# Row maxima placed four heads at a time, 24 tiles ahead of the scores, in a fused feed-forward, attention and feed-forward kernel

## The chip, the cores and the metric

The kernel runs on one core of one Trainium2 chip. Its time is the device time of one execution in microseconds (us); before the change it was 1416.57 us, the median of three runs (1413.86 to 1420.42). A core has engines that work side by side, each on its own list of instructions, in order: PE (TensorE, matrix products and transposes), DVE (VectorE), ACT (ScalarE, also an issuer of DMAs), POOL (GpSimd) and SP (SyncE, which here only issues DMAs). They meet at semaphores. PE writes its products to PSUM, which has eight banks of 128 x 512 floats; DMAs move data between the on-chip SBUF and DRAM.

## The reference

```
x = x + 0.5 * ffn(layernorm(x))       # 8 experts, each token goes to its best two
x = x + attention(layernorm(x))       # 16 heads of width 16
x = x + 0.5 * ffn(layernorm(x))

attention(X):                         # X: 8 sequences of 512 tokens, 256 wide
    q, k, v = split(X @ W_qkv + b_qkv)
    p   = softmax(q @ k.T / sqrt(16)) # over the keys, for each head and sequence
    out = (p @ v) @ W_out + b_out
```

All values are float32. The softmax is computed with the exact maximum over the 512 keys for each query, as the reference does; it is this maximum that the change is about.

## The kernel before

The first feed-forward part takes the first third of the time, the attention the second, the second feed-forward part the last. The change touches only the attention.

The attention works in 16 units U = 0 to 15. Unit U is sequence b = U // 2 and half c = U % 2 of the heads, so eight heads. A unit has 32 steps s, and each step has one score tile: the keys of one block of 128 against all 512 queries of one head, the transpose of what a row softmax would take. On such a tile the maximum over keys cannot be subtracted by a per-row bias. So the kernel gets it first from another product, then hands it to the score product itself: the stack `qst`, which holds the queries of a pair of heads, has one more row for each head (rows 48 and 112) with the negated maximum of each query, and `kst` has a row of ones there. The score product then comes out with the maximum already subtracted.

Getting the maxima for a unit takes 32 tiles, four blocks of 128 queries for each of eight heads:

- `pe_max` (line 831): PE multiplies one block of queries with all 512 keys, into one of three PSUM banks that are used in turn (the ring).
- `dve_max` (line 857): DVE takes the maximum of each row and puts it into a column of `mx`.
- `pe_max_row` (line 840): once all columns are there, PE transposes `mx` into a ring bank.
- `act_max_row` (line 845): ACT copies it, negated, to `mT`, waits for its own copy, and issues two DMAs that put it into the two rows of `qst`.

`ring_free` (line 815) tells what PE waits for before it writes a ring bank: the reduction of the tile that was there three places ago (semaphore `max_reduced`), or ACT's copy where the transposed row was there. The row takes a place of the ring itself, the one behind the first two tiles of the next unit.

The order of work is written out by hand. `pe_unit`, `act_unit` and `dve_unit` (lines 1029, 1123, 1172) go through the 32 steps of a unit and put each further piece of work at a fixed step. In each step PE issues one maximum tile that is `LEAD` + 32 = 40 tiles ahead of the score, then the score tile of this step (`pe_score`, line 865), which waits for the exponential of two steps ago, as the scores have two banks. ACT takes the exponential (`act_exp`, line 876). At steps 10, 18 and 26, and at step 2 for the unit before, PE multiplies eight tiles of probabilities with V (`pe_pv`, line 883; 16 matmuls at once in the trace). Since the maxima are more than a unit ahead, a unit number -1 stands before unit 0: in it and in the loop ahead of it, 40 maximum tiles are made and no score. The last 40 steps in turn have no maximum tile.

The remaining work has its steps too. In an odd unit up to 11 the next sequence is prepared (`prepared`): its rows are normalised on ACT (`act_rows`, line 721, steps 8 and 9), transposed (L334) and multiplied with the weights (L738); from unit 3 on, odd units also route the tokens of a finished sequence to the experts (`routed`), mostly small DVE operations at steps 1 to 9. In even units V is computed (L745), the output projection is made (L939, steps 13 to 17) and, at step 31, the router's logits (L360). In every unit but the first, DVE normalises the heads of the unit before at step 8 (`dve_normalise`, line 910).

Ahead of unit 0, `sp_first` (line 957) has SP store the prepared q and k of the first two sequences to DRAM and load them back as stacks. Those of sequence 1 lie in the buffers of the probabilities until they are stored; hence ACT waits ahead of its first exponential for all four groups of stores (line 1129, semaphore `parts_stored`).

## Time and profile before

| | |
|---|---|
| median of 3 runs | 1416.57 us |
| the profiled execution | 1416.5 us, span 1414.7 us, mean granted clock 0.966 |
| PE busy | 1259.7 us (89%) |
| DVE busy | 763.6 us (54%) |
| ACT busy | 525.1 us (37%) |
| maximum products L837, x512 | 255.3 us busy |
| maximum reductions L862, x512 | 333.0 us busy |
| scores L873, x512 | 217.3 us busy |
| exponentials L880, x512 | 293.6 us busy |

The span runs from the first instruction to the last. The attention lies between about 438 and 1100 us of it; its first maximum tile starts at 465.88 us and its first score at 490.63 us. A PE that is shown as busy need not be at its peak, since its matmuls are pipelined. The granted clock is the share of 2.4 GHz that PE was allowed; 0.50 is 1.2 GHz.

### The profile page before, as it was taken

Reading aid. Unit: us, or ns where it says so; the run is one execution under the profiler, and the core shown is the slowest. Engines: PE = TensorE matmul, PEld = TensorE weight load, DVE = VectorE, ACT = ScalarE, POOL = GpSimd, SP = SyncE. Lnnn points to the kernel's source line nnn. Section 1 sums busy time; section 2 is a strip of 40 time slices with the busy share of each in tenths; the row PEclk is TensorE's granted clock in tenths of the full one; section 3 lists DMA queues with packets and bytes.
Section 4 is the critical chain, followed back from the end, with each engine's and each line's share of the span. In section 5 each row is a group of like instructions: output and inputs, shape, how many; then the busy total and the mean of one; then the engine's idle time right before and its main releaser. Section 6 shows DMA issues by size and latency. Waiting matters only on the chain.

```text
span 1414.7 us, 22863 instructions
## 1 busy us (share of the span) xinstructions
PE 1259.7 (89%) x5748; PEld 795.2 (56%) x5749; DVE 763.6 (54%) x2220; ACT 525.1 (37%) x1005; POOL 410.1 (29%) x328
## 2 busy tenths in 40 slices
PE   4545999999995999999999999999984699999997
PEld 4543766766663445555554555455433466766665
DVE  6672333333333876777767777778614333333333
ACT  3001222222211175665656565657651122222221
POOL 2776333333331100020303030302021333333333
PEclk9999999999997799999999999999987799999999
DMA  9833444344335845443435344543022334344343
GB/s 328 290 111 101 65 64 65 65 63 67 64 45 102 179 71 106 76 129 69 119 69 129 70 127 76 111 95 79 20 70 79 86 64 67 64 64 66 63 65 41
DMA packets 105526, 130.32 MB, mean 92 GB/s; under 512 B 16368, under 2 KB 78320, under 8 KB 105200
## 3 DMA queue, kind: packets, MB, share of 16 engines
q1 hardware_dynamic: 75968, 90.92, 27.1%
q0 software_dynamic: 27456, 36.46, 15.6%
q10 hardware_dynamic: 2032, 2.12, 0.9%
q8 instruction: 30, 0.49, 0.2%
q14 instruction: 40, 0.33, 0.1%
HBM read 67.45 MB, written 63.87 MB: 93 GB/s over the span
## 4 chain that ended last, share of the span: by engine, by line
PE 74%; DVE 8%; ACT 5%; issue 5%; POOL 5%; DMA 1%; ACTq 1%; SPq 0%; DVEq 0%; POOLq 0%
PE ps L587 18%; PE ps L605 17%; PE ps L873 7%; PE ps L837 7%; PE ps L893 6%; PE ps L596 4%; POOL xs_lists L457 4%; PE ps L738 4%; DVE mx L862 4%; PE ps L578 2%; ACT probs L880 2%; PE ps L939 2%; PE ps L745 2%; PE ps L360 2%; ACT w2s L724 1%
## 5 line engine op out<-in xcount | busy, mean ns | idle before, releaser
L862 DVE TENSOR_REDUCE mx<-ps 128x1 f32<-128x512 f32 x512 | 333.0, 683 | 130.1 <-PE ps L837 128.5
L880 ACT ACTIVATE probs<-ps 128x512 f32<-128x512 f32 x512 | 293.6, 602 | 209.0 <-PE ps L873 202.3
L587 PE MATMUL ps<-w1s,xT 128*128 x576 | 275.7, 602 | 0.3 <-issue 0.3
L605 PE MATMUL ps<-w2s,osb 128*128 x1152 | 272.2, 379 | 0.0
L837 PE MATMUL ps<-kst,qst 128*128 128x512 f32 x512 | 255.3, 509 | 9.0 <-DVE mx L862 5.7
L873 PE MATMUL ps<-qst,kst 128*128 128x512 f32 x512 | 217.3, 427 | 7.1 <-ACT probs L880 6.4
L605 PEld LDWEIGHTS ps<-w2s,osb 128*128 128x128 f32 x1152 | 207.8, 190 | 22.4
L632 DVE COPY osb<-ps 128x512 f32<-128x512 f32 x144 | 99.6, 692 | 212.1 <-PE ps L596 212.1
L673 POOL DMA_INDIRECT out<-attn,tidx x72 | 111.9, 1554 | 194.3 <-DMA out<-attn,tidx 177.6
L673 POOL DMA_INDIRECT x_after_ffn<-attn,tidx x72 | 111.5, 1548 | 183.7 <-DMA x_after_ffn<-attn,tidx 172.7
L618 ACT COPY xT<-ps 128x256 f32<-128x256 f32 x144 | 53.6, 372 | 290.9 <-PE ps L578 290.7
L623 ACT ACTIVATE parts<-ps 128x512 f32<-128x512 f32 x144 | 86.1, 598 | 203.1 <-PE ps L587 203.1
L328 POOL TENSOR_TENSOR rstd<-veps,mhalf 128x4 f32<-128x4 f32 x24 | 24.7, 1028 | 464.5 <-DVE veps L303 464.3
L642 DVE TENSOR_SCALAR attn<-ps,wrow 128x256 f32<-128x256 f32 x144 | 69.6, 484 | 153.5 <-PE ps L605 153.5
L837 PEld LDWEIGHTS ps<-kst,qst 128*128 128x128 f32 x512 | 100.0, 196 | 89.4 <-DVE mx L862 48.1
L587 PEld LDWEIGHTS ps<-w1s,xT 128*128 128x128 f32 x576 | 99.9, 193 | 71.7 <-issue 71.6
L873 PEld LDWEIGHTS ps<-qst,kst 128*128 128x128 f32 x512 | 97.7, 192 | 72.1 <-ACT probs L880 55.1
L893 PE MATMUL ps<-probs,vs 128*17 128x512 f32 x1024 | 125.3, 608 | 0.0
L596 PEld LDWEIGHTS ps<-ident,parts 128*128 128x128 f32 x576 | 72.0, 141 | 75.1 <-issue 74.9
L578 PE MATMUL ps<-ident,parts 128*128 128x128 f32 x288 | 56.6, 279 | 37.8 <-DMA parts<-xs_lists 37.8
L596 PE MATMUL ps<-ident,parts 128*128 128x128 f32 x576 | 86.4, 273 | 0.0
L457 POOL DMA_INDIRECT xs_lists<-w2s,slot x56 | 54.4, 971 | 87.0 <-DVE slot L447 60.2
(150 smaller groups left out, 1065.0 us busy)
## 6 DMA issues: line engine op xcount, KB each, us to landing
parts<-xs_lists SPq DMA_DIRECT2D x144, 130.0 KB, 2.1
qst<-qk_parts SPq DMA_DIRECT2D x96, 128.0 KB, 4.1
kst<-qk_parts SPq DMA_DIRECT2D x90, 128.0 KB, 5.4
qk_parts<-parts SPq DMA_DIRECT2D x28, 256.0 KB
qk_parts<-w2s SPq DMA_DIRECT2D x28, 256.0 KB
w2s<-in_L_ffn_W SPq DMA_DIRECT2D x13, 512.0 KB, 8.3
x<-in_L_attn_X SPq DMA_DIRECT2D x8, 512.0 KB, 5.1
w1s<-in_L_ffn_W SPq DMA_DIRECT2D x8, 512.0 KB, 8.1
```

The costliest lines, as they stand in the source:

```text
L457: nc.gpsimd.indirect_dma_start(out=xs_dram[:, :], out_offset=bass.IndirectOffsetOnAxis(ap=slots_of(r, b)[:, i, k:k + 1], axis=0), in_=xn[: ...
L587: mm = nc.tensor.matmul(ps[:, 2 + w, :], xsT[:, w, c * P:(c + 1) * P], w1s[:, ds(e, 1), c:c + 1, :].rearrange("p a b f -> p (a b f)"), sta ...
L596: mm = nc.tensor.transpose(ps[:, 4 + w, c * P:(c + 1) * P], hid[:, w, c * P:(c + 1) * P], ident[:])
L605: mm = nc.tensor.matmul(ps[:, 6 + w, 0:D], hidT[:, w, c * P:(c + 1) * P], w2s[:, ds(e, 1), c:c + 1, :].rearrange("p a b f -> p (a b f)"), ...
L623: nc.scalar.activation(hid[:, w, :], ps[:, 2 + w, :], ACT.Relu).then_inc(q.relu, 1)
L632: nc.vector.tensor_copy(hidT[:, w, :], ps[:, 4 + w, :]).then_inc(q.hT, 1)
L673: nc.gpsimd.indirect_dma_start(out=total[:, :], out_offset=bass.IndirectOffsetOnAxis(ap=tidx[:, j:j + 1], axis=0), in_=ysb[:, j % 4, :], i ...
L837: nc.tensor.matmul(ps[:, max_bank(U, s), :], qst[:, ubuf(U), pair, qt * P:(qt + 1) * P], kst[:, ubuf(U), 2 * pair + par, :], start=True, s ...
L862: nc.vector.tensor_reduce(mx[:, U % 2, col:col + 1], ps[:, max_bank(U, s), :], AXX, ALU.max).then_inc(s_red, 1)
L873: nc.tensor.matmul(ps[:, 4 + s % 2, :], kst[:, ubuf(U), 2 * pair + par, kt * P:(kt + 1) * P], qst[:, ubuf(U), pair, :], start=True, stop=T ...
L880: nc.scalar.activation(probs[:, (32 * U + s) % PSLOTS, :], ps[:, 4 + s % 2, :], ACT.Exp, scale=LOGIT_SCALE).then_inc(s_exp, 1)
L893: mm = nc.tensor.matmul(ps[32 * hh:32 * hh + VW, O_BANK, :], vs[:, vbuf(b), kt, h, :], probs[:, (32 * U + 4 * m + hh) % PSLOTS, :], start= ...
```

## The change

A group is now four heads, 16 tiles, instead of eight heads and 32. Group n = 2U + g is half g of unit U. Each unit so has two transposes, two copies and two pairs of DMAs instead of one; a DMA now carries 8 rows of 128 values instead of 16. The rows of group 2U + 1 are made at step 9 (PE) and 10 (ACT) of unit U itself and are needed at its step 16; those of the next unit's first group at steps 25 and 26, as the whole row was before. `LEAD` is now 24 in all, so unit -1 is gone: 24 maximum tiles are made ahead of the first score, and the last 24 steps have none. The stack of unit U + 1 is first read at step 8 of unit U.

```diff
-        LEAD = 8
+        LEAD = 24
...
+        def place(t):
+            return t if t < 2 else t + 1
+
         def ring_free(eng, h):
-            U, r = divmod(h - 3, 33)
+            n, r = divmod(h - 3, 17)
             if h < 3:
                 return
             if r == 2:
-                if U >= 1:
-                    eng.wait_ge(s_mev, U)
+                if n >= 1:
+                    eng.wait_ge(s_mev, n)
             else:
-                eng.wait_ge(s_red, 32 * U + (r if r < 2 else r - 1) + 1)
+                eng.wait_ge(s_red, 16 * n + (r if r < 2 else r - 1) + 1)
...
+        def pe_max_row(eng, n):
+            ring_free(eng, 17 * (n + 1) + 2)
+            eng.wait_ge(s_red, 16 * n + 16)
+            nc.tensor.transpose(ps[0:16, negated_bank(n), 0:P], mx[:, n % 2, :], ident[:]).then_inc(s_mtr, 1)
+
+        def act_max_row(eng, n):
+            U, g = divmod(n, 2)
+            eng.wait_ge(s_mtr, n + 1)
+            if n >= 1:
+                eng.wait_ge(s_mrow[1 - g], 32 * ((n - 1) // 2) + 32)
+            nc.scalar.activation(mT[:], ps[0:16, negated_bank(n), 0:P], ACT.Copy, scale=-1.0).then_inc(s_mev, 1)
+            eng.wait_ge(s_mev, n + 1)
             for par in range(2):
                 r = 64 * par + 3 * DH
-                eng.dma_start(qst[r:r + 1, ubuf(U), :, :].bitcast(F32), mT[16 * par:16 * par + 16, :].bitcast(F32)
-                              ).then_inc(s_mrow[c], 16)
+                eng.dma_start(qst[r:r + 1, ubuf(U), 2 * g:2 * g + 2, :].bitcast(F32), mT[8 * par:8 * par + 8, :].bitcast(F32)
+                              ).then_inc(s_mrow[g], 16)
...
         def pe_score(eng, U, s):
             b, c = divmod(U, 2)
-            if s == 0:
-                eng.wait_ge(s_mrow[c], 32 * b + 32)
+            if s % 16 == 0:
+                eng.wait_ge(s_mrow[s // 16], 32 * U + 32)
...
             for s in range(32):
-                V, t = divmod(32 * (U + 1) + s + LEAD, 32)
+                V, t = divmod(32 * U + s + LEAD, 32)
                 if V < NU:
                     pe_max(eng, V, t)
+                if s == 9:
+                    pe_max_row(eng, 2 * U + 1)
                 if s == 25 and U + 1 < NU:
-                    pe_max_row(eng, U + 1)
+                    pe_max_row(eng, 2 * U + 2)
...
+                if s == 10:
+                    act_max_row(eng, 2 * U + 1)
                 if U + 1 < NU and s == 26:
-                    act_max_row(eng, U + 1)
+                    act_max_row(eng, 2 * U + 2)
...
-        UNITS = range(-1, NU)
+        UNITS = range(NU)
...
             for t in range(LEAD):
                 pe_max(eng, 0, t)
+                if t == 17:
+                    pe_max_row(eng, 0)
```

The program's rows at three places show what moved. In the changed kernel the line numbers are a little higher: the maximum product is L841 (L837 before), its transpose L847 (L843), the score L878 (L873), the product with V L898 (L893), the exponential L885 (L880), the copy of the row L854 (L850) and its DMAs L858 (L854).

First PE, from the end of the preparation to the first scores. Before:

```order
L745 MATMUL ps<-wqkv,xT 128x256 x8
L837 MATMUL ps<-kst,qst 128x512 x34
L843 MATMUL ps<-ident,mx 32x128
L837 MATMUL ps<-kst,qst 128x512 x7
L873 MATMUL ps<-qst,kst 128x512
```

And with the change:

```order
L745 MATMUL ps<-wqkv,xT 128x256 x8
L841 MATMUL ps<-kst,qst 128x512 x18
L847 MATMUL ps<-ident,mx 16x128
L841 MATMUL ps<-kst,qst 128x512 x7
L878 MATMUL ps<-qst,kst 128x512
```

Sixteen maximum tiles fewer stand ahead of the first score; seven tiles still lie between the transpose and it.

Second PE at steps 7 to 10 of an odd unit that prepares and routes (`exps`: exponentials done; `max_reduced`: reductions done; L369 and L371 are the router's). Before:

```order
L837 MATMUL ps<-kst,qst 128x512 [waits max_reduced]
L873 MATMUL ps<-qst,kst 128x512 [waits exps]
L369 MATMUL ps<-both,upper 128x32 [waits r1_counts_ready]
L371 MATMUL ps<-cum,ones 128x32
L837 MATMUL ps<-kst,qst 128x512 [waits max_reduced]
L873 MATMUL ps<-qst,kst 128x512 [waits exps]
L837 MATMUL ps<-kst,qst 128x512 [waits max_reduced]
L873 MATMUL ps<-qst,kst 128x512 [waits exps]
L893 MATMUL ps<-probs,vs 17x512 [waits heads_copied,v_copied,exps]
```

And with the change:

```order
L841 MATMUL ps<-kst,qst 128x512 [waits max_reduced,stack_loaded0]
L878 MATMUL ps<-qst,kst 128x512 [waits exps]
L369 MATMUL ps<-both,upper 128x32 [waits r1_counts_ready]
L371 MATMUL ps<-cum,ones 128x32
L841 MATMUL ps<-kst,qst 128x512 [waits max_reduced]
L847 MATMUL ps<-ident,mx 16x128 [waits max_reduced]
L878 MATMUL ps<-qst,kst 128x512 [waits exps]
L841 MATMUL ps<-kst,qst 128x512 [waits max_reduced]
L878 MATMUL ps<-qst,kst 128x512 [waits exps]
L898 MATMUL ps<-probs,vs 17x512 [waits heads_copied,v_copied,exps]
```

The transpose has come in between the maximum tile and the score of step 9. It waits for the last reduction of its group, that of step 7, and since it takes a place of the ring, the maximum tile of step 10 now waits for the reduction of step 8 where it waited for that of step 7.

Third ACT, from its first wait for the stores through step 10 of unit 0 and on. Before:

```order
L850 ACTIVATE mT<-ps 32x128 [waits max_transposed]
L854 DMA qst<-mT 1x16x128 [waits max_negated]
L854 DMA qst<-mT 1x16x128
L880 ACTIVATE probs<-ps 128x512 [waits scores,parts_stored]
L880 ACTIVATE probs<-ps 128x512 [waits scores] x11
L880 ACTIVATE probs<-ps 128x512 [waits pv,scores] x9
```

And with the change:

```order
L854 ACTIVATE mT<-ps 16x128 [waits max_transposed]
L858 DMA qst<-mT 1x8x128 [waits max_negated]
L858 DMA qst<-mT 1x8x128
L885 ACTIVATE probs<-ps 128x512 [waits scores,parts_stored]
L885 ACTIVATE probs<-ps 128x512 [waits scores] x10
L854 ACTIVATE mT<-ps 16x128 [waits max_row_placed0,max_transposed]
L858 DMA qst<-mT 1x8x128 [waits max_negated]
L858 DMA qst<-mT 1x8x128
L885 ACTIVATE probs<-ps 128x512 [waits scores]
```

The first exponential waits for the stores in both kernels; behind the eleventh one ACT now has a copy and two DMAs more to issue.

## Rows read from the trace of the kernel before

**Rows 1.** PE's waits from 496 to 1022 us: waiter, releaser, total us, times, longest

```profile
PE ps L837 <- DVE mx L862: 5.1, 12, 0.9
PE ps L843 <- DVE mx L862: 1.1, 6, 0.2
```

**Rows 2.** Timeline ahead of unit 0: start us, us, engine, line, operation, idle before

```profile
466.39 20.50 DVE L862 TENSOR_REDUCE mx<-ps 128x1 f32<-128x512 f32 x34 [0.61 <-PE ps L837]
487.31 2.66 SPq L788 DMA_DIRECT2D qst<-qk_parts  x6
490.63 0.79 PE L873 MATMUL ps<-qst,kst 128*128 128x512 f32 x1
491.52 0.60 ACT L880 ACTIVATE probs<-ps 128x512 f32<-128x512 f32 x1 [5.00 <-PE ps L873]
494.87 4.16 ACT L880 ACTIVATE probs<-ps 128x512 f32<-128x512 f32 x7 [0.26 <-PE ps L873]
```

**Rows 3.** Timelines of PE and DVE, steps 7 to 10 of unit 10

```profile
864.01 1.27 DVE L862 TENSOR_REDUCE mx<-ps 128x1 f32<-128x512 f32 x2
864.07 0.40 PE L837 MATMUL ps<-kst,qst 128*128 128x512 f32 x1
864.80 0.45 PE L837 MATMUL ps<-kst,qst 128*128 128x512 f32 x1
865.21 0.24 DVE L915 RECIPROCAL rs<-ps 128x16 f32<-128x16 f32 x1
```

**Rows 4.** Timelines of PE, DVE and ACT, steps 6 to 15 of unit 11

```profile
901.28 1.29 DVE L862 TENSOR_REDUCE mx<-ps 128x1 f32<-128x512 f32 x2
902.62 0.50 PE L837 MATMUL ps<-kst,qst 128*128 128x512 f32 x1
903.33 0.68 DVE L862 TENSOR_REDUCE mx<-ps 128x1 f32<-128x512 f32 x1
905.96 1.06 ACT L880 ACTIVATE probs<-ps 128x512 f32<-128x512 f32 x2
908.78 0.60 ACT L729 COPY xT<-ps 128x512 f32<-128x512 f32 x1
909.53 1.10 PE L738 MATMUL ps<-xT,wqkv 128*128 128x512 f32 x2
```

**Rows 5.** Timelines of DVE, PE and ACT, steps 24 to 27 of unit 12

```profile
958.54 0.69 DVE L862 TENSOR_REDUCE mx<-ps 128x1 f32<-128x512 f32 x1
958.64 0.27 PE L843 MATMUL ps<-ident,mx 128*32 128x128 f32 x1 [0.19 <-DVE mx L862]
959.29 0.50 PE L837 MATMUL ps<-kst,qst 128*128 128x512 f32 x1
961.65 0.25 ACT L850 ACTIVATE mT<-ps 32x128 fp32r<-32x128 f32 x1
963.19 1.09 ACT L880 ACTIVATE probs<-ps 128x512 f32<-128x512 f32 x2 [1.28 <-PE ps L873]
```

**Rows 6.** Timelines of PE and DVE, steps 8 to 10 of unit 13

```profile
976.37 0.50 PE L837 MATMUL ps<-kst,qst 128*128 128x512 f32 x1
977.00 0.68 DVE L862 TENSOR_REDUCE mx<-ps 128x1 f32<-128x512 f32 x1
977.03 1.91 PE L893 MATMUL ps<-probs,vs 128*17 128x512 f32 x16
```

**Rows 7.** Timeline of PE, step 25 of unit 14 to step 10 of unit 15

```profile
1023.03 0.27 PE L843 MATMUL ps<-ident,mx 128*32 128x128 f32 x1 [1.09 <-DVE mx L862]
1030.27 3.06 PE L360 MATMUL ps<-wg,xT 128*128 128x8 f32 x16
1043.16 1.91 PE L893 MATMUL ps<-probs,vs 128*17 128x512 f32 x16
```

**Rows 8.** The row's DMAs (L854): how long until they landed

```profile
DMA to landing us min/median/max: 1.8/2.4/4.4
```

**Rows 9.** A 4 us stretch: busy us of PE, PEld, DVE, ACT, POOL, granted clock, DMA share

```profile
591.00:595.00 4.00, 4.00 (x21) 1.10 (x20) 3.23 (x19) 1.20 (x3) 0.00 (x0) 0.64 1.09 133
```

More of the change, by code:

```diff
@@ L831, in pe_max, with max_bank, negated_bank @@
+        def max_bank(n, t):
+            return (17 * n + place(t)) % 3
+        def negated_bank(n):
+            return (17 * (n + 1) + 2) % 3
         def pe_max(eng, U, s):
             b, c = divmod(U, 2)
+            n, t = 2 * U + s // 16, s % 16
             if s == 0:
                 eng.wait_ge(s_ld[ubuf(U)], LOADS * (U // 3) + LOADS)
-            ring_free(eng, 33 * U + (s if s < 2 else s + 1))
+            ring_free(eng, 17 * n + place(t))
             pair, par, qt = s // 8, s % 2, (s % 8) // 2
-            nc.tensor.matmul(ps[:, max_bank(U, s), :], qst[:, ubuf(U), pair, qt * P:(qt + 1) * P],
+            nc.tensor.matmul(ps[:, max_bank(n, t), :], qst[:, ubuf(U), pair, qt * P:(qt + 1) * P],
@@ L857, in dve_max @@
         def dve_max(eng, U, s):
-            if s == 0 and U >= 2:
-                eng.wait_ge(s_mtr, U - 1)
+            n, t = 2 * U + s // 16, s % 16
+            if t == 0 and n >= 2:
+                eng.wait_ge(s_mtr, n - 1)
             eng.wait_ge(s_mm, 32 * U + s + 1)
-            col = 16 * (s % 2) + s // 2
-            nc.vector.tensor_reduce(mx[:, U % 2, col:col + 1], ps[:, max_bank(U, s), :], AXX, ALU.max
+            col = 8 * (s % 2) + t // 2
+            nc.vector.tensor_reduce(mx[:, n % 2, col:col + 1], ps[:, max_bank(n, t), :], AXX, ALU.max
@@ L1029, in pe_unit @@
         def pe_unit(eng, U):
[L1030 removed]
             pr, vv, pj, rt = prepared(U), valued(U), projected(U), routed(U)
             for s in range(32):
[L1033 removed]
+                V, t = divmod(32 * U + s + LEAD, 32)
                 if V < NU:
                     pe_max(eng, V, t)
+                if s == 9:
+                    pe_max_row(eng, 2 * U + 1)
                 if s == 25 and U + 1 < NU:
[L1037 to L1042 removed]
+                    pe_max_row(eng, 2 * U + 2)
+                pe_score(eng, U, s)
+                if s in (10, 18, 26):
+                    for m in (0, 1):
+                        pe_pv(eng, U, (s - 10) // 4 + m)
                 if U >= 1:
@@ L1054, in pe_unit @@
                         pe_heads(eng, 2 * U - 1, A_BANK)
-                if scored and s == (26 if U % 2 else 22):
+                if s == (26 if U % 2 else 22):
                     if U % 2 == 0:
@@ L1123, in act_unit @@
         def act_unit(eng, U):
-            scored = 0 <= U
             pr, pj, rt = prepared(U), projected(U), routed(U)
             for s in range(32):
-                if scored:
-                    if U == 0 and s == 0:
-                        eng.wait_ge(s_part, 4 * STORES)
-                    act_exp(eng, U, s)
+                if U == 0 and s == 0:
+                    eng.wait_ge(s_part, 4 * STORES)
+                act_exp(eng, U, s)
                 if U >= 1 and s == 4:
                     act_heads(eng, 2 * U - 1)
-                if scored and s == 20:
+                if s == 20:
                     if pj is not None:
@@ L1185, in dve_unit @@
                     dve_normalise(eng, 2 * U - 1, A_BANK)
-                if scored and s == (28 if U % 2 else 24):
+                if s == (28 if U % 2 else 24):
                     dve_normalise(eng, 2 * U, A_BANK if U % 2 else T_BANK)
@@ L1477, in _ @@
             act_first(eng)
+            act_max_row(eng, 0)
             for U in UNITS:
```

30 lines of the change are left out of this document (4 added, 26 removed).

## The prediction

> **What bounds the kernel now.** I read the page's busy shares first: PE is busy 89% of the span, and nearly all of the attention. Next the waits of PE inside the attention: it waits little, and for the reduction of a maximum tile 5.1 us in all [rows 1]. So a step costs what PE takes for it, or ACT, whose exponentials follow each other at 0.6 us at best (seven in 4.16) [rows 2]. Two stretches are different, and the change is about them. Ahead of the first score, PE has maximum tiles alone and goes at DVE's pace: 34 reductions in 20.50 us, 0.60 us each [rows 2]. And in the last 40 steps there is no maximum tile, so ACT sets the pace. The third view was the timelines of PE, DVE and ACT side by side around the steps where the new transposes stand.
>
> **The start.** Sixteen tiles fewer ahead of the first score would be 16 x 0.60 = 9.6 us [rows 2]. But the first exponential also waits for the stores of sequence 1. These are done when SP, which waits for the same semaphore, goes on at 487.31; the first exponential ran at 491.52 [rows 2]. No part of that chain of stores waits for the maxima, so it does not move. In the changed kernel the first score can come at about 490.63 - 9.6 = 481.0; ACT and, two scores later, PE then stand until about 487.35. That leaves 491.52 - 487.35 = 4.2 us of the 9.6. PE has the low clock there: from 491.52 to 494.87 four exponentials took 3.35 us, 0.84 each, then seven took 4.16, 0.59 each [rows 2]. The clock came up 4.2 us after pairs of products had begun at 490.63. If it does so again after 487.35, about one us more is run at the slow pace, which costs 1.0 x (1 - 0.6/0.84) = 0.3. Start: **-3.9 us**. Bounds: -9.6 if nothing holds the exponential, -3 if the low clock lasts twice as long.
>
> **The end.** Steps 24 of unit 14 to 7 of unit 15 now have maximum tiles as all before them. What that costs can be read from a twin. Units 12 and 14 have the same work from step 24 on, units 13 and 15 the same up to step 10, but in the first pair the maximum tiles are there. From the transpose at step 25 to the product with V at step 10 it took 977.03 - 958.64 = 18.39 us with them [rows 5, 6], and 1043.16 - 1023.03 = 20.13 without [rows 7]. Fewer tiles took longer, as PE idled and its clock fell: the logits took 3.06 us there [rows 7]. With the tiles in place I expect the 18.39. End: **-1.7 us**. Bounds: 0 if the clock falls all the same, -1.9 as the best.
>
> **The sixteen new transposes.** A transpose itself is short, 0.27 us with its latency [rows 5]. Its place in the ring is dearer. The transpose at step 9 needs the reduction of step 7, and the maximum tile of step 10 now needs that of step 8, not that of step 7. Step 25 of unit 12 has that same pattern already, and shows that the wait is real: the reduction of step 24 ended at 958.54 + 0.69 = 959.23, and the tile behind the transpose started at 959.29 [rows 5]. So the new start of the step-10 tile is the end of reduction 8 and 0.06.
>
> Even units 2 to 12: reductions 7 and 8 are the pair of 1.27 us from 864.01, so reduction 8 ends at 865.28, and the tile starts at 865.34 where it was at 864.80 [rows 3]: 0.55 later. DVE had no slack there, as the reciprocal follows at once. Nothing behind it gives this back, since PE waits next for ACT's copies, which hang on the scores. 6 x 0.55 = **+3.3 us**.
>
> Odd units 3 to 11: DVE does the router's weights between reductions 7 and 8. Reductions 6 and 7 are the pair from 901.28; reduction 8 starts only at 903.33 and ends at 904.01, so the tile moves from 902.62 to 904.07: 1.45 late [rows 4]. ACT has slack of its own here, but it now has the row to place between exponentials 10 and 11. In unit 12 this took 963.19 - 961.65 = 1.54 us of ACT, with the issue of two DMAs [rows 5]. Exponential 10 starts at 905.96 as before, since it waits for ACT's own normalised rows; the next would start at about 906.44, and now does at 906.44 + 1.54 = 907.98. Two exponentials, a copy, an exponential and the copy at 908.78 follow, at some 0.48 us each and with 0.4 us of slack among them: the copy moves to about 909.9, and the product at 909.53, which waits for it, to 910.65 [rows 4]. That is 1.1 and not 1.45. 5 x 1.1 = **+5.5 us**.
>
> Unit 13 routes and prepares nothing: reduction 8 ends at 977.68, the tile moves from 976.37 to 977.74, 1.37 late [rows 6]. Behind the product with V, steps 11 to 17 ran at DVE's 0.6 a step before and will run at ACT's 0.6, and give back perhaps 0.2: **+1.2 us**. Unit 1 prepares but does not route; between 0.55 and 1.1 I take **+0.8**. Units 0 and 14, with a lighter DVE, at about the transpose's own slot, 0.2 each: **+0.4**. Unit 15 has no tile at step 10: **0**. Bounds of the whole: 16 transposes at 0.1 if every wait is hidden, +1.6; and 15 x 1.45, +21.8, if each unit is as late as unit 11.
>
> The other 15 rows, at steps 25 and 26, stay as they are but for their size. ACT's copy and DMAs at step 10 stand behind the last exponential before PE's product with V, which keeps PE for 1.9 us [rows 6]; so outside odd preparing units the 1.54 us of ACT are covered. Queued behind them is only the exponential of step 11; if the cover were gone, 10 units would lose up to 1.5 us each.
>
> The rows must land by step 16. The DMAs took 2.4 us in the median and 4.4 at most [rows 8]; from their issue to step 16 there is the rest of the product with V and five steps of 0.6, about 4.5 us. I count nothing for it, but see the rivals. The Trainium skill (DMA: Bandwidth & Descriptors, Rules for kernel authors) says to gather many small transfers into large ones, as below 64 KB one mostly pays overhead; the 32 more DMAs here are as small as can be. By that rule they land no sooner than the bigger ones did, and the cost is ACT's issue time alone, which stands in the sum already.
>
> **The clock.** The waits of 1.4 us come on top of a wait at step 8 in odd units, with the router's thin matmuls between. The trace has stretches at half speed in the middle of the attention: in the 4 us from 591 the clock was 0.64 [rows 9], and logits at the low clock took 3.06 us [rows 7]. A fall costs about 1 us. I count one and a half more of them than before: **+1.5 us**, between -2 (those of before gone) and +9. The Trainium skill (TensorE: Matmul & The Clock Gate, A second HAM failure mode: psum-queue depth-cycling) tells of a kernel whose short idles between groups of matmuls, as it went through PSUM banks, made the clock swing. Taken in full that is the third rival below; unit 13 and its wait of rows 6 do not show it so far.
>
> **The sum.** -3.9 - 1.7 + 3.3 + 5.5 + 1.2 + 0.8 + 0.4 + 0 + 1.5 = +7.1 us. The profiled execution took 1416.5 us, as good as the median of 1416.57, so 1416.5 + 7.1 = **1423.6 us**, slower by 0.5%. About 0.5%, 7 us, is what a measurement of this kernel can tell from no change; the forecast lies on that edge.
>
> **Rivals.**
>
> The waits are absorbed, and the kernel is not slower. Place: step 10. If ACT rather than PE sets the pace from step 10 to 18, its queue of exponentials is full, and a PE that comes 0.5 us late finds them still at work. Then the transposes cost their slots, 16 x 0.1 = 1.6, and the sum is -3.9 - 1.7 + 1.6 = -4.0: 1412.5. For it: ACT is near 0.6 us a step in the light steps. Against it: in unit 10 the product with V follows at once, during which ACT runs dry. It decides from a slack of ACT of half a us at step 10. Chance 0.14.
>
> The start gives more than 4.2. If the exponential were not held until 487.35, the start would give 9.6 and the sum be +1.4: 1417.9. Against it: the wait on the stores stands in ACT's rows of both programs. Chance 0.06.
>
> The clock falls in most odd units. Seven falls of 1.3 us in place of one and a half: 1423.6 + 5.5 x 1.3 = 1431. For it: the idle of PE from step 8 to 10 of an odd unit grows from about 1 to over 2 us within 5. Against it: the wait at step 8 alone is followed by no fall before. Chance 0.18.
>
> The second rows land late. If they take the 4.4 us rather than the 2.4, step 16 waits half a us in most units: 16 x 0.5 = +8, 1431.6. For it: stacks and stores share the DMA engines. Against it: the 2.4 is a median over all units. Chance 0.12.
>
> **How the numbers follow.** The forecast has 0.50, with its own range 1419 to 1428. Slower by over 0.5%, above 1423.65: half of it, 0.25, and of the last two rivals 0.15 and 0.10, so 0.50. Within 0.5%: 0.25 + 0.09 + 0.05 + 0.03 + 0.02 = 0.44. Faster: 0.05 of the absorbed waits and 0.01: 0.06. The range 1415 to 1431 leaves out about 0.1 below and 0.1 above.
>
> **What the new profile must show.** The first exponential at about 487.3, with ACT idle before it on the stores, and PE idle before the third score. PE's waits of the transpose and of the maximum tile for the reduction up from 6 us to over 15. The product with V at step 10 late by about 0.55 in even and 1.4 in odd units, and each pair of an even and a preparing odd unit longer by 1.7 in all. No wait of a score at step 16 for a DMA. From unit 14 to 15 about 18.4 us and full clock. If unit pairs are not longer, the third step is wrong; if the first exponential comes before 486, the first is.

## The result, and the profile after

The changed kernel is slower. Its median is 1437.09 us of 5 runs (1435.8 to 1439.67), that of the kernel before 1415.51 us of 5 (1413.86 to 1420.42): a ratio of 1.0145 with the 95% interval 1.0123 to 1.0168, or 20.5 us. The two medians differ by 21.6. The forecast was 1423.6 us, 7.1 us slower, with the range 1415 to 1431. So the sign was right, and the loss is three times the one forecast. The profiled execution took 1439.67 us, the slowest of the five and 2.6 us above the median.

These are the busy shares of the changed kernel's page, and the rows of its section 5 for the maximum products (L841), the reductions (L867), the scores (L878) and the exponentials (L885):

```profile
span 1437.8 us, 23007 instructions
PE 1268.1 (88%) x5764; PEld 794.9 (55%) x5765; DVE 766.3 (53%) x2220; ACT 527.9 (37%) x1021; POOL 410.2 (29%) x328
...
L867 DVE TENSOR_REDUCE mx<-ps 128x1 f32<-128x512 f32 x512 | 335.8, 685 | 160.3 <-PE ps L841 158.7
L885 ACT ACTIVATE probs<-ps 128x512 f32<-128x512 f32 x512 | 294.3, 602 | 236.3 <-PE ps L878 218.5
...
L841 PE MATMUL ps<-kst,qst 128*128 128x512 f32 x512 | 253.0, 497 | 14.2 <-DVE mx L867 10.2
L878 PE MATMUL ps<-qst,kst 128*128 128x512 f32 x512 | 220.9, 433 | 14.2 <-ACT probs L885 8.4
```

The work is nearly the same: the 512 reductions cost 335.8 us against 333.0, the 512 maximum products 253.0 against 255.3. The span grew by 23.1 us. PE's busy time grew by 8.4 of them, from 1259.7 to 1268.1, with 6.1 in the products with V, which took 131.4 us in place of 125.3. The other 14.7 us are idle time of PE. These are its waits from 480 to 1045 us (waiter, what it waited for, us in all, times, the longest):

```profile
PE ps L841 <- DVE mx L867: 9.7, 18, 1.0
...
PE ps L878 <- ACT probs L885: 5.8, 14, 2.5
PE ps L878 <- DMA qst<-mT: 5.5, 2, 3.0
PE ps L847 <- DVE mx L867: 5.0, 20, 0.4
```

The waits of the tile and of the transpose for a reduction are 14.7 us in all. Before, they were 7.3 in the same stretch (6.2 in the shorter one of [rows 1]). A growth to over 15 was forecast. The row with the DMA was not: two scores wait for the rows of the maxima, for 5.5 us. The first of these waits, 2.54 us ahead of the very first score, costs nothing, as the first exponential waits longer still for the stores; the second, 2.99 us, does cost time.

To place the loss I compare the start of each product with V in the two timelines, which stands at steps 2, 10, 18 and 26 of the units. Of the 23.1 us, 2.2 lie ahead of the attention: the first maximum tile starts at 468.10 in place of 465.88. A second trace of the kernel before has it at 468.08, so that this is ordinary spread. From the first maximum tile to the last product with V it is 616.73 us in place of 596.42, 20.3 more, and 0.6 lie behind. The 20.3 come in these places:

| place (start of the product with V, against before) | us |
|---|---|
| up to step 10 of unit 0 | -3.5 |
| steps 10 to 26 of unit 0 | +4.5 |
| unit 1 | +1.05 |
| step 10 of even units 2 to 12 | 6 x 0.6 = +3.7 |
| step 10 of unit 14 | +0.2 |
| odd units 3 to 13 | +12.3, of it 5 x 1.5 + 1.1 = 8.6 without the clock |
| the transpose at step 25 of unit 14 to step 10 of unit 15 | -1.5 |
| step 10 of unit 15 to the last one | +3.4 |

Three stretches are worth seeing in rows. First the start: timeline of PE, of ACT and of the DMA issues of SP and ACT (SPq, ACTq), ahead of unit 0 and in it.

```profile
485.71 0.79 PE L878 MATMUL ps<-qst,kst 128*128 128x512 f32 x1 [2.54 <-DMA qst<-mT]
...
489.66 2.66 SPq L788 DMA_DIRECT2D qst<-qk_parts  x6
489.67 1.09 ACT L885 ACTIVATE probs<-ps 128x512 f32<-128x512 f32 x2 [10.49 <-DMA qk_parts<-probs]
...
497.95 1.29 ACTq L858 DMA_DIRECT2D qst<-mT  x2
...
505.25 0.71 PE L878 MATMUL ps<-qst,kst 128*128 128x512 f32 x1 [2.99 <-DMA qst<-mT]
```

The first exponential is held by the stores for 10.49 us. It starts 21.57 us after the first maximum tile, where it was 491.52 - 465.88 = 25.64 before [rows 2]. That it stands at 489.67 and not at 487.3 is the 2.2 us ahead of the attention. But look at the last line: the score of step 16 starts only at 505.25, since it waits for the second row of maxima of unit 0, whose two DMAs are issued from 497.95 on. The chain of waits of the same stretch (start us, us, what) puts 6.59 us on one of the two transfers:

```profile
497.95 0.63 ACTq L858
498.58 0.03 issue
498.61 6.59 DMA qst<-mT
505.21 0.04 issue
505.25 0.71 PE ps L878
```

Counted from the start of the issues it is 7.3 us. Before, the slowest row took 4.4 us to land [rows 8].

Second, steps 8 to 11 of unit 11, PE, DVE and ACT, to be read against [rows 4]:

```profile
917.51 0.50 PE L841 MATMUL ps<-kst,qst 128*128 128x512 f32 x1
...
918.20 0.27 PE L847 MATMUL ps<-ident,mx 128*16 128x128 f32 x1 [0.19 <-DVE mx L867]
...
918.81 0.69 DVE L867 TENSOR_REDUCE mx<-ps 128x1 f32<-128x512 f32 x1
...
919.55 0.50 PE L841 MATMUL ps<-kst,qst 128*128 128x512 f32 x1 [0.85 <-DVE mx L867]
...
921.92 0.25 ACT L854 ACTIVATE mT<-ps 16x128 fp32r<-16x128 f32 x1
...
922.21 1.32 ACTq L858 DMA_DIRECT2D qst<-mT  x2
...
923.63 1.09 ACT L885 ACTIVATE probs<-ps 128x512 f32<-128x512 f32 x2 [1.45 <-PE ps L878]
```

The mechanism is the forecast one, within 0.01 us: reduction 8 ends at 918.81 + 0.69 = 919.50, and the tile behind the transpose starts at 919.55. In unit 10 the pair of reductions 7 and 8 ends at 877.67 + 1.28 = 878.95, and the tile starts at 879.00.

Third, the clock. The products with V at steps 2 and 10 of unit 11 in the trace of before, then in that of after, with start and length:

```profile
894.24 1.91 PE L893 MATMUL ps<-probs,vs 128*17 128x512 f32 x16
...
903.28 1.91 PE L893 MATMUL ps<-probs,vs 128*17 128x512 f32 x16
```

```profile
908.92 3.19 PE L898 MATMUL ps<-probs,vs 128*17 128x512 f32 x16
...
920.21 1.91 PE L898 MATMUL ps<-probs,vs 128*17 128x512 f32 x16
```

The same 16 matmuls took 3.19 us in place of 1.91. The windows of the changed kernel there (length, then busy us of PE, PEld, DVE, ACT, POOL, then the granted clock, the share of the DMA engines and GB/s) show why:

```profile
904.00:908.00 4.00, 3.68 (x23) 2.84 (x22) 1.73 (x4) 2.31 (x5) 0.00 (x0) 1.00 0.53 99
908.00:912.00 4.00, 4.00 (x18) 0.79 (x17) 3.36 (x19) 1.22 (x3) 0.00 (x0) 0.57 1.00 144
```

From 908 to 912 the granted clock is 0.57, mostly 1.2 GHz; the sixteen thin matmuls of the router's logits end some 1.3 us before the first slow matmul, at 906.92. So a product with V of more than 2.1 us is a mark of a fall of the clock, which can be counted over a whole trace. In the trace of before there are three: one in the middle (unit 3) and two at the end (steps 2 and 26 of unit 15, 3.02 and 2.70 us). In that of after there are eight: one in unit 0, five in the middle (step 2 of units 5, 7, 9, 11 and 13), and two at the end, of 3.42 and 3.62 us. The mark misses a fall that is over before the product: from step 26 of unit 4 to step 2 of unit 5 the trace of before took 10.77 us, with a granted clock of 0.70 in the window from 664 to 668, and from step 26 of unit 6 to step 2 of unit 7 only 9.54. So the falls are also counted further down by the granted clock itself.

### The profile page after: what moved, and what is told of

Read it like the earlier page. It is cut to its first block, busy times and chain, and to the rows that moved or that the text cites. A ratio compares the mean times of both kernels' runs of the same rounds, so it can differ in the third digit from the quotient of the medians.

```text
span 1437.8 us, 23007 instructions
## 1 busy us (share of the span) xinstructions
PE 1268.1 (88%) x5764; PEld 794.9 (55%) x5765; DVE 766.3 (53%) x2220; ACT 527.9 (37%) x1021; POOL 410.2 (29%) x328
## 4 chain that ended last, share of the span: by engine, by line
PE 70%; DVE 8%; issue 6%; ACT 5%; POOL 5%; DMA 3%; ACTq 1%; SPq 1%; DVEq 0%; POOLq 0%
PE ps L587 18%; PE ps L605 17%; PE ps L898 7%; PE ps L878 6%; PE ps L841 5%; PE ps L596 4%; POOL xs_lists L457 4%; DVE mx L867 4%; PE ps L738 4%; ACT probs L885 3%; PE ps L578 2%; PE ps L944 2%; ACT w2s L724 1%; PE ps L745 1%; ACTq L858 1%
## 5 line engine op out<-in xcount | busy, mean ns | idle before, releaser
L867 DVE TENSOR_REDUCE mx<-ps 128x1 f32<-128x512 f32 x512 | 335.8, 685 | 160.3 <-PE ps L841 158.7
L885 ACT ACTIVATE probs<-ps 128x512 f32<-128x512 f32 x512 | 294.3, 602 | 236.3 <-PE ps L878 218.5
L841 PE MATMUL ps<-kst,qst 128*128 128x512 f32 x512 | 253.0, 497 | 14.2 <-DVE mx L867 10.2
L878 PE MATMUL ps<-qst,kst 128*128 128x512 f32 x512 | 220.9, 433 | 14.2 <-ACT probs L885 8.4
L841 PEld LDWEIGHTS ps<-kst,qst 128*128 128x128 f32 x512 | 98.7, 193 | 93.1 <-DVE mx L867 53.5
L878 PEld LDWEIGHTS ps<-qst,kst 128*128 128x128 f32 x512 | 98.5, 193 | 78.4 <-ACT probs L885 54.9
L898 PE MATMUL ps<-probs,vs 128*17 128x512 f32 x1024 | 131.4, 634 | 0.0
```

The source lines that it names most:

```text
L841: nc.tensor.matmul(ps[:, max_bank(n, t), :], qst[:, ubuf(U), pair, qt * P:(qt + 1) * P], kst[:, ubuf(U), 2 * pair + par, :], start=True, s ...
L867: nc.vector.tensor_reduce(mx[:, n % 2, col:col + 1], ps[:, max_bank(n, t), :], AXX, ALU.max).then_inc(s_red, 1)
L878: nc.tensor.matmul(ps[:, 4 + s % 2, :], kst[:, ubuf(U), 2 * pair + par, kt * P:(kt + 1) * P], qst[:, ubuf(U), pair, :], start=True, stop=T ...
L885: nc.scalar.activation(probs[:, (32 * U + s) % PSLOTS, :], ps[:, 4 + s % 2, :], ACT.Exp, scale=LOGIT_SCALE).then_inc(s_exp, 1)
L898: mm = nc.tensor.matmul(ps[32 * hh:32 * hh + VW, O_BANK, :], vs[:, vbuf(b), kt, h, :], probs[:, (32 * U + 4 * m + hh) % PSLOTS, :], start= ...
```

## The experiments

The theory after this reading: (a) in the middle the transposes at step 9 cost what they make PE wait for DVE, whatever the lead and the size of the start; (b) the 4.5 us of unit 0 come from the row's DMAs beside SP's loads of the stack of unit 2; (c) the rest is more falls of the clock, about one us each. Its rivals: the shorter lead itself costs time throughout; the row lands late because its transfers are small; the extra time of odd units is ACT's copy and DMA issues, not the wait for DVE. Each kernel is compared with the kernel before, run in the same session on the same chip; between sessions the median of the kernel before goes from 1415.5 to 1418.9 us.

### Groups of four, but the old lead

```diff
-        LEAD = 24
+        LEAD = 40
...
-                if s == 9:
-                    pe_max_row(eng, 2 * U + 1)
+                if s == 9 and U + 1 < NU:
+                    pe_max_row(eng, 2 * U + 2)
```

The diffs of the experiments show their main lines. The rows at steps 9 and 25 are now both for the next unit, and both rows of unit 0 are made ahead of it.

> Groups of four heads as in the changed kernel, but the maxima run 40 tiles ahead again, so each row is placed 16 steps before it is needed; start and end are those of the kernel before. Theory (the new transposes cost through the ring of banks and the clock falls with them, 13 to 17 us in the middle of the attention): 1429 to 1433 us, product with V at step 10 late by 0.6 in even and 1.5 or more in odd units, no score waits for a row. Rival (the cost lies in the short lead: late rows and the start): within 3 us of the kernel before, 1415 to 1419.

Measured: 1430.72 us (1429.77 to 1433.56) against 1416.43, ratio 1.01 (1.0072 to 1.0128). The middle is as in the changed kernel: even units lose 0.6 at step 10, odd units that prepare and route as much as there, and unit 13, here without a fall, 1.37 - 0.24 = 1.1. The late row of unit 0 is gone (from step 10 to 18 it is 0.07 us longer than before, where the changed kernel is 3.97 longer). PE's waits from 480 to 1045 us:

```profile
PE ps L841 <- DVE mx L867: 9.7, 17, 1.1
...
PE ps L847 <- DVE mx L867: 5.9, 20, 1.1
```

The 9.7 us of the tile's waits stay at the old lead. So the loss in the middle belongs to the place of the transposes and not to the shorter lead, which was the first rival.

### SP's stack of unit 2 behind the row of unit 0

```diff
                 sp_parts(eng, 1, c)
+            eng.wait_ge(s_mrow[1], 32)
             sp_stack(eng, 1, 0)
```

`sp_stack(eng, 1, 0)` loads the first half of sequence 1, which is unit 2. What SP issues behind it waits as well.

> The changed kernel, but SP issues the stack of unit 2 and the rows of sequence 2 only once the second row of unit 0 is placed. Theory (that row landed late, 3 us of PE's wait, because its DMA shared the engines with these loads): the row lands within 3 us of its issue, PE does not wait at step 16 of unit 0, and 3 to 4.5 us come back: 1432 to 1434. Rival (the row is late by its position alone): the wait stays, and the time is 1437 or, as the loads now end later, more.

Measured: 1432.53 us (1430.32 to 1436.06) against 1416.43, ratio 1.0106 (1.0074 to 1.0139). From step 10 to 18 of unit 0 it is 0.07 us longer than before, where the changed kernel is 3.97 longer. Of PE's two waits on a row one is left, that for the very first row:

```profile
PE ps L878 <- DMA qst<-mT: 2.2, 1, 2.2
```

The timeline of the issues there shows the order that did it:

```profile
495.52 1.29 ACTq L858 DMA_DIRECT2D qst<-mT  x2
497.99 2.66 SPq L788 DMA_DIRECT2D qst<-qk_parts  x6
```

Without the loads ahead of them the row's DMAs were in place when SP went on at 497.99, 2.5 us after the issue began, where it took 7.3 in the changed kernel. The transfers are the same two, as small as there, so the size alone is not the cause; the loads in front of them are. In the changed kernel SP had issued fourteen of them from 489.66 on, and in the windows from 492 to 500 the DMA engines were busy throughout (share 1.10). The Trainium skill (DMA: Bandwidth & Descriptors, Issuing engines are not separate DMA queues) says that transfers started by different engines end up on the same 16 DMA engines and interleave there. By that, a row issued by ACT gains nothing from not standing in SP's line, and this pair of traces agrees: 7.3 us from the start of the issues behind the loads, 2.5 without them.

### The router's weights behind reduction 8

```diff
-                    if s == 7:
+                    if s == 9:
                         dve_weights(eng, r1, rt, xn_r)
```

> The changed kernel, but DVE makes the router's weights of odd units at step 9, behind the reduction of step 8, and not at step 7. Theory (PE waits for reduction 8 at the tile of step 10, as the transpose takes a place of the ring): the wait in the six routing units shrinks by 0.8 to 1 us each, 5 to 6 us in all: 1431 to 1432. If the clock's falls also come from that wait, they go as well: 1426 to 1428. Rival (ACT's issue of the row's DMAs is what makes odd units longer): no gain over 1 us.

Measured: 1430.91 us (1428.9 to 1431.37) against 1416.43, ratio 1.0091 (1.0065 to 1.0118). PE's waits:

```profile
PE ps L847 <- DVE mx L867: 4.9, 20, 0.4
PE ps L841 <- DVE mx L867: 4.8, 13, 1.0
```

The tile waits 4.8 us in all in place of 9.7. Units 7 and 13, whose products with V are not long here, lose 0.68 and 0.61 at step 10, as even units do, in place of 1.67 and 1.37. ACT's copy and its two DMA issues are still there in odd units; so these make little of the price, and the operations of DVE ahead of reduction 8 make most. The median is 6 us below that of the changed kernel; five odd units at 1.0 and unit 13 at 0.7 are 5.7.

### Groups of four, a lead of 32, and the transposes at steps 1 and 17

```diff
-        LEAD = 24
+        LEAD = 32
...
-                if s == 9:
+                if s == 1:
                     pe_max_row(eng, 2 * U + 1)
-                if s == 25 and U + 1 < NU:
+                if s == 17 and U + 1 < NU:
                     pe_max_row(eng, 2 * U + 2)
```

ACT's copies go to steps 2 and 18 likewise.

> Groups of four heads, 32 tiles ahead: rows at steps 1 and 17 instead of 9 and 25, needed 15 steps later, 8 tiles fewer ahead of the first score than before. Theory: the start still gains about 4 us, since the first exponential is held by the stores and not by the maxima; no late row in unit 0; DVE is not behind at steps 1 and 17 as it is at 8, so transposes cost 0.1 to 0.3 us each: 1412 to 1420 us with the clock falls open. Rival (each transpose costs 0.6 us wherever it stands): 1424 or more.

Measured: **1409.51 us** (1407.65 to 1411.97, 7 runs) against 1416.43, ratio 0.9948 (0.9931 to 0.9965). This kernel is faster than both. PE's waits from 480 to 1045 us:

```profile
PE ps L841 <- DVE mx L867: 5.0, 13, 0.8
...
PE ps L847 <- DVE mx L867: 0.4, 2, 0.2
```

The transposes wait for 0.4 us in all, the tiles for as much as before the change [rows 1]. Step 10 of the odd units without a fall costs nothing (-0.1 to 0 in units 1, 9 and 13), and step 26 of each even unit comes 0.7 earlier, since the transpose at step 25 of before had its own price and is gone too. The start gives -3.6, steps 2 and 10 of unit 15 come 2.57 and 1.12 earlier, and no product with V is over 2.1 us between unit 1 and step 18 of unit 15. The clock does fall in the middle, though, twice, ahead of step 2 of units 7 and 11, and each fall costs 0.8 us against the odd units without one. One of the windows:

```profile
736.00:740.00 4.00, 4.00 (x23) 1.70 (x21) 3.49 (x19) 1.94 (x4) 0.00 (x0) 0.67 1.09 143
```

The end of the attention, timeline of PE:

```profile
1034.03 1.91 PE L898 MATMUL ps<-probs,vs 128*17 128x512 f32 x16
1040.41 1.91 PE L898 MATMUL ps<-probs,vs 128*17 128x512 f32 x16
1047.31 2.86 PE L898 MATMUL ps<-probs,vs 128*17 128x512 f32 x16
```

So smaller groups by themselves cost little where the ring has slack: of the second transpose, copy and pair of DMAs in each unit, only some 0.17 us show, at step 2 of even units. This kernel changes the lead and the place of the transposes at once, as the one follows from the other. A second single run, on another chip, took 1411.05 us. There two products in the middle were long, and the start gave only 1.7 us. The first exponential came 21.77 us after the first maximum tile in place of 21.31, so the stores account for 0.5 of the difference of 1.9. The rest is the clock, as the windows from 492 to 496 show, first here and then in the second run:

```profile
492.00:496.00 4.00, 4.00 (x23) 1.77 (x26) 3.08 (x5) 3.50 (x7) 0.00 (x0) 1.00 1.11 138
```

```profile
492.00:496.00 4.00, 3.69 (x9) 2.61 (x9) 2.67 (x5) 2.85 (x5) 0.00 (x0) 0.50 1.08 136
```

### The same with the weights at step 9

```diff
-                    if s == 7:
+                    if s == 9:
                         dve_weights(eng, r1, rt, xn_r)
```

In the kernel with lead 32 and the transposes at steps 1 and 17.

> Groups of four heads, 32 tiles ahead, rows at steps 1 and 17, and the router's weights at step 9 instead of 7. Theory (moving the weights helps only where a transpose stands at step 9): within 1.5 us of the version with 32 tiles alone, 1408 to 1411. Rival (the weights ahead of reduction 8 cost PE time in any order): 3 to 5 us less, 1404 to 1406.

Measured: 1409.07 us (1406.59 to 1411.66, 6 runs) against 1418.66, ratio 0.9937 (0.9914 to 0.996). It is the kernel above within the spread. The tile's waits are 3.9 us in all in place of 5.0, but this trace has six long products in the middle (2.62 to 2.79 us), where the one above had none and two falls. It has the fewest waits for DVE of all and as many falls as any: falls don't simply follow the waits.

### The kernel before, with DVE made late

```diff
+                if V < NU and rt is not None and s == 7:
+                    eng.wait_ge(s_mm, 32 * V + t + 1)
+                    for k in range(2):
+                        nc.vector.tensor_reduce(spare_mx[:, k:k + 1], ps[:, max_bank(V, t), :], AXX, ALU.max)
```

Two reductions whose results nobody reads stand ahead of reduction 7 in the routing units; no transpose, copy or DMA is added.

> The kernel before, with no transpose added, but in the six routing units DVE takes the maximum of the tile at step 7 two more times into a spare column, so reductions 7 and 8 are 1.2 us late. Theory (the price of odd units is PE's wait for DVE at step 10, and nothing of the transpose or its DMAs): product with V at step 10 late by 1.1 to 1.2 us in each of the six, 6 to 7 us in all, 1422 to 1424 with the clock falls of before. If a longer unit pair alone brings a clock fall at nearly every router's logits, 4 us more: 1427 to 1429. Rival (a wait of DVE is absorbed in ACT's slack): under 2 us.

Measured: 1430.16 us (1429.39 to 1433.99) against 1418.66, ratio 1.0096 (1.0064 to 1.0128). Unit 9 of its trace, PE and DVE:

```profile
831.25 1.28 DVE L1181 TENSOR_REDUCE spare_mx<-ps 128x1 f32<-128x512 f32 x2
...
832.45 0.68 DVE L863 TENSOR_REDUCE mx<-ps 128x1 f32<-128x512 f32 x1
...
833.18 0.50 PE L838 MATMUL ps<-kst,qst 128*128 128x512 f32 x1 [1.06 <-DVE mx L863]
```

The waits of the tile are 11.5 us in all. Units 9 and 13, which have no fall, lose 1.20 and 1.19 us at step 10. With falls the odd units lose up to 2.3, and the end 4.6, with three products of 3.62, 3.42 and 3.62 us there. So a late reduction alone makes the price of an odd unit: six units at 1.2 are 7.2 us. But the total is 11.5, above both figures that were expected. This trace has three falls in the middle, where the kernel before has two and none in its two traces, and the longer end. The order of work at the end is untouched in this kernel, so its longer falls there are an effect of something earlier, or chance; one trace doesn't tell which.

### Eight heads, with the row at step 17

```diff
-        LEAD = 8
+        LEAD = 16
...
-                if s == 25 and U + 1 < NU:
+                if s == 17 and U + 1 < NU:
                     pe_max_row(eng, U + 1)
```

> Eight heads a group as before, but 48 tiles ahead, so the one transpose of a unit stands at step 17 instead of 25. Theory (a transpose is priced by the step where it stands: at 25 of even units it costs 0.7, at 17 about nothing): the start is 8 x 0.6 = 4.8 us longer, the middle 5 us shorter, in all 1413 to 1419. Rival (the gain of the version with 32 tiles came from groups of four): 1420 to 1422.

Measured: 1416.03 us (1410.11 to 1417.19, 10 runs) against 1418.66, ratio 0.998 (0.9964 to 0.9997). Eight more tiles ahead of the first score cost 3.34 us at the start, and each even unit comes 0.71 to 0.74 us earlier at step 26. That is the same 0.7 as with groups of four. So that part of the gain comes from the place of the transpose and not from the size of its group.

### Step 9 filled with matmuls

```diff
-            nc.tensor.matmul(ps[:, 4 + s % 2, :], kst[:, ubuf(U), 2 * pair + par, kt * P:(kt + 1) * P],
-                             qst[:, ubuf(U), pair, :], start=True, stop=True).then_inc(s_sc, 1)
+            for k in range(4 if s == 9 and U % 2 and U >= 3 else 1):
+                mm = nc.tensor.matmul(ps[:, 4 + s % 2, :], kst[:, ubuf(U), 2 * pair + par, kt * P:(kt + 1) * P],
+                                      qst[:, ubuf(U), pair, :], start=True, stop=True)
+            mm.then_inc(s_sc, 1)
```

The changed kernel, with the score tile of step 9 made four times over in the odd units from 3 on, so that PE works where it waited. This kernel and those of the next part ran on another chip than the ones above.

> The changed kernel, but in the seven odd units from 3 on PE makes the score tile of step 9 four times, three of them thrown away, in the time in which it waits for DVE anyway. If the clock falls come from PE's idling in that wait, they get rarer: at most two of the six behind the logits, and 4 us back, 1432 to 1434. If they come from the thin matmuls of the logits and the idling around them alone, nothing changes: 1435 to 1439, again five or six falls in the middle. Extra cost of the fill if it doesn't fit the wait: up to 0.7 us a unit.

Measured: 1433.47 us (1431.16 to 1435.73) against 1418.91, ratio 1.0099 (1.008 to 1.0118). Odd units lose at step 10 as in the changed kernel, and the long products in the middle are six, not fewer than five. The fill took the waits (the tile's are 4.9 us in all, of 9.7) and not the falls. Against the kernel before of its own session it is 14.6 us slower, where the changed kernel was 21.6. That some us came back with as many falls fits neither expectation. The two traces differ by 2.8 us, and 3.0 lie behind step 10 of unit 15, where this one has one long product fewer. In that stretch the changed kernel itself differs by 4.4 between its two traces, so this gain is not shown to come from the fill.

### Three kernels a second time

The changed kernel, the kernel before and that with lead 32 were run once more as they are.

> The changed kernel once more, for where PE's clock falls. If the falls belong to the program, they stand at the same places: behind the logits ahead of units 5, 7, 9, 11 and 13, and twice in the second half of unit 15. If they are luck, other logits are hit and the end has one fall or none. Time 1434 to 1439.

> The kernel before once more, for where the clock falls. If its two or three falls in the middle belong to it, they stand again ahead of units 3 and 5; if the number is luck, it may be none or five, and the time moves by about 1 us for each.

> The version with 32 tiles once more. Its first trace had no long fall in the middle and one at the end. If that was luck, this one has up to six and is up to 6 us longer (1406 to 1414); the parts without a fall are the same to 0.1 us.

The changed kernel again took 1437.16 us, the kernel before 1417.5. The table counts products with V longer than 2.1 us, in the units 1 to 13 and from unit 14 on. Its second column counts the falls in the units 1 to 13 by the granted clock (under 0.97 in a window of 4 us; two windows side by side are one fall). The last column is the time from the first maximum tile to the last product with V:

| trace | long, units 1 to 13 | falls there by the clock | long, units 14, 15 | us |
|---|---|---|---|---|
| before | 1 | 2 | 2 | 596.4 |
| before again | 0 | 0 | 2 | 594.3 |
| eight heads, row at 17 | 3 | 4 | 2 | 594.0 |
| after | 5 | 5 | 2 | 616.7 |
| after again | 5 | 5 | 1 | 615.2 |
| groups of four, lead 40 | 5 | 5 | 1 | 610.1 |
| stack behind the row | 6 | 6 | 2 | 613.0 |
| weights at 9 | 3 | 4 | 2 | 609.5 |
| step 9 filled | 6 | 6 | 1 | 614.0 |
| DVE late | 3 | 3 | 3 | 609.5 |
| lead 32 | 0 | 2 | 1 | 587.0 |
| lead 32 again | 2 | 4 | 0 | 589.6 |
| lead 32, weights at 9 | 6 | 6 | 0 | 589.3 |

The end differs as much between two executions: behind step 10 of unit 15 the changed kernel is 3.4 us longer than before in its first trace and 1.0 shorter in its second. And from step 18 of unit 14 to step 10 of unit 15 it gives 1.5 us in the first trace and only 0.2 in the second, where the product at step 2 of unit 15 is slow again, 2.76 us.

The place isn't fixed: the first trace of after has its falls at step 2 of odd units, the second mostly at step 10. There the windows of the second trace read:

```profile
916.00:920.00 4.00, 2.75 (x14) 1.54 (x12) 3.59 (x16) 1.70 (x4) 1.01 (x1) 1.00 0.92 111
920.00:924.00 4.00, 3.15 (x15) 0.79 (x18) 3.41 (x14) 3.18 (x7) 0.29 (x1) 0.68 0.02 4
```

PE was busy for 2.75 of 4 us, waiting at steps 8 to 10 with the router's thin matmuls between, and then the granted clock fell to 0.68. In the first trace the fall came behind the logits instead, in the same units.

## Why the prediction was wrong, step by step

Most terms of the sum held in size. Three did not: the price of an odd unit in part, the late row, which was put at nothing, and the clock. Against the terms of the prediction, from the first maximum tile on:

| term | forecast | measured |
|---|---|---|
| start | -3.9 | -3.5 |
| end, unit 14 to step 10 of 15 | -1.7 | -1.5 |
| even units 2 to 12 | +3.3 | +3.7 |
| odd units 3 to 11, without falls | +5.5 | about +7.5 |
| unit 13, read in the kernel with lead 40 | +1.2 | +1.1 |
| unit 1 | +0.8 | +1.05 |
| units 0 and 14 | +0.4 | +0.2 (unit 14) |
| rows that land late | 0 | +4.5 |
| the clock | +1.5 | about +7.2 (what is left) |
| sum | +7.1 | +20.3 |

**The start: right.** The stores and not the maxima set the first exponential, and 9.6 us of tiles gave 4.1 at the exponential and 3.5 at the first product with V. The clock was still low, 0.61 from 492 to 496, as forecast, but for longer: the exponentials come at the slow pace until 495.36, 5.7 us after the first one could run, where 4.2 had been taken. The other trace of the changed kernel gives 3.3.

**The end: right in size in this trace, and partly luck.** The first two products with V of unit 15 are not slow. In the second trace the first one is, and the gain is 0.2. What wasn't in the step is that the falls came back later in the same unit, at steps 18 and 26; they are under the clock below.

**The ring and the reduction of step 8: right.** The new start of the tile is the end of reduction 8 and 0.05 us in both parities; even units lose 0.6 and give nothing back. Of the odd units the step that failed is "That is 1.1 and not 1.45", the give-back of 0.35. In unit 11 ACT goes on at 923.63, 1.71 us after its copy began at 921.92, where the 1.54 of unit 12 had been used [rows 5]. With no fall the way from step 2 to step 10 took 10.71 us (unit 3 after) in place of 9.04 (unit 11 before), 1.67 more, and only 0.13 to 0.25 were given back up to step 18. Of the 1.67, 1.44 lie behind the start of reduction 6, as forecast; the other 0.23 lie ahead of it, and no run here says why. So an odd unit costs 1.5, read without a fall from unit 3 alone, and five of them 2 us more than forecast. The experiment with DVE alone late and that with the weights at step 9 show that most of it is DVE's lateness.

**"The rows must land by step 16 ... I count nothing for it": wrong.** This is the first step that failed, a wait put at nothing. In the fifteen units from 1 to 15 nothing waits, as forecast. But unit 0 is another case: SP had just issued the stack of unit 2, and the row landed behind fourteen loads, 6.59 us after its issue. PE waited 3.0 us and then ran at a granted clock of 0.67 from 504 to 508, 4.5 us in all. The median and maximum of [rows 8] were taken from rows that never stood in that place, as the second row of unit 0 did not exist. The rival "the second rows land late" had the cause ("stacks and stores share the DMA engines") but put it in most units at half a us each; it is in one unit at 4.5. Moving SP's loads behind the row took it away.

**"I count one and a half more of them": wrong.** This is the larger step that failed. That falls cost time stood in the prediction; the number of them was off: five in the middle in both traces of after, against two and none before. What is left of the 20.3 us for the clock is 7.2. It splits into 3.4 at the end of unit 15, where two products took 3.42 and 3.62 us, and some 4 in the middle. The 3.4 are bad luck of this execution, as the second trace has -1.0 there; the falls in the middle are in both. Each is about one us, as forecast: unit 11 lost 0.41 + 2.25 - 0.13 = 2.5 with a fall, and 1.5 is the price without. The argument against the third rival, that the wait at step 8 alone was followed by no fall before, was a reading of one trace; there the idle time had been shorter by 1.4 us. The Trainium skill (TensorE: Matmul & The Clock Gate, A second HAM failure mode: psum-queue depth-cycling) tells of a clock that swings where short idles stand between groups of matmuls on cycling PSUM banks. The traces agree in part: kernels with the transposes at step 9, or with DVE late, have 3 to 6 falls in the middle, the kernel before 2 and 0. But the kernels without that wait, with the transpose at step 17 or at steps 1 and 17, have 2 to 6, the most in the one with the fewest waits for DVE, and filling the wait with matmuls left six. So what decides on a single fall is not shown by these runs, and neither is it that more waits cause more falls. Why the changed kernel has five stays open.

**The chances.** The third and fourth rival, with 0.18 and 0.12, each gave 1431 alone. Parts of both came together, which the range took for one or the other; a result of 1437 needed both.

## What to carry to other kernels

A transpose that takes a place in a ring of three buffers costs what the ring's next user then waits for: look for the steps at which the reducing engine is on time, and put it there. Here steps 1 and 17 in place of 9 and 25, with the lead of 32 tiles that goes with them, turned a loss of 1.4% into a gain of 0.5%. A transfer that gets a deadline is to be priced by what is queued in front of it at the moment of its first use, not by the median of its kind.

## What the runs showed of the hardware

- Two row transfers of 8 rows of 128 values, issued by ACT, were in place 7.3 us after the start of their issue while fourteen stack loads issued by SP were under way, and after 2.5 us without them.
- The clock falls in different places of the same program. Two executions of one kernel had five long products with V in the middle each, all at step 2 in one and four of five at step 10 in the other. A fall costs about one us: from step 2 of unit 1 to step 2 of unit 14 the kernel before took 479.4 us with two falls and 477.9 with none, and that with lead 32 took 477.0 with two and 478.9 with four. The long products took 2.2 to 3.6 us in place of 1.91.
- Filling a wait with matmuls, so that the waits of the maximum tile went from 9.7 to 4.9 us in all, left six long products in the middle where there had been five.
- The clock can come up at different times in two executions of one kernel: with lead 32 it was 1.00 from 492 to 496 in one and 0.50 in the other, and the start gave 3.6 and 1.7 us. The stores that gate the first exponential moved by 0.5 us between the two.
